# Mixer steps: rectified keys and attention divisor made on ScalarE, reciprocals one place later

**Profile.** The page is one execution under the profiler, slowest core; times in us unless marked ns, Lnnn a source line. Parts: engine busy times, 40 slices in busy tenths (PEclk is TensorE's granted clock), DMA queues, the critical chain, the costliest instruction groups (busy, mean ns, idle before and its releaser), DMA issues. The chain is left out here.

```text
span 5062.3 us, 106063 instructions
## 1 busy us (share of the span) xinstructions
PE 4198.0 (83%) x16426; PEld 2347.8 (46%) x16427; DVE 3760.5 (74%) x8164; ACT 3190.2 (63%) x10234; POOL 3444.4 (68%) x3493
## 2 busy tenths in 40 slices
PE   4888898788888888678888888888888888874898
PEld 3666555566666666522222222222222222254566
DVE  7666666788889888667877787888887888747223
ACT  5454433377777777367777777777777777774221
POOL 4777777777777777777777777777777777703500
PEclk9999999999999999889999999999999999995899
DMA  4444444444444444366666676667666766750000
GB/s 134 137 155 157 149 151 148 148 131 134 132 134 134 132 133 133 106 190 195 204 197 197 196 202 197 203 200 202 201 201 196 201 201 201 198 168 1 29 17 26
DMA packets 496922, 781.30 MB, mean 154 GB/s; under 512 B 165704, under 2 KB 269768, under 8 KB 496845
## 3 DMA queue, kind: packets, MB, share of 16 engines
q1 hardware_dynamic: 337100, 339.03, 25.5%
q0 software_dynamic: 159744, 441.38, 25.5%
HBM read 518.04 MB, written 262.02 MB: 154 GB/s over the span
## 5 line engine op out<-in xcount | busy, mean ns | idle before, releaser
L1248 POOL DMA_INDIRECT region_c<-y_d,scratch x1712 | 1742.4, 1018 | 545.2 <-issue 397.7
L1379 PE MATMUL ring<-region_c,scratch 128*128 128x512 f32 x3424 | 1723.1, 626 | 333.7 <-DVE region_c L1315 333.5
L545 POOL DMA_INDIRECT sorted_d<-scratch x1616 | 1590.3, 984 | 551.0 <-issue 499.6
L1047 PE MATMUL ring<-scratch 128*128 128x256 f32 x3232 | 902.6, 404 | 245.8 <-DVE scratch L636 153.0
L1379 PEld LDWEIGHTS ring<-region_c,scratch 128*128 128x128 f32 x3424 | 587.2, 191 | 973.4 <-issue 973.4
L1331 ACT ACTIVATE bank<-region_c,scratch 128x64 f32<-128x64 f32 x3424 | 957.1, 302 | 55.0 <-DMA region_c<-y_d,scratch 54.9
L1340 ACT ACTIVATE acc<-ring x857 | 505.0, 589 | 569.5 <-PE ring L1379 544.0
L1047 PEld LDWEIGHTS ring<-scratch 128*128 128x128 f32 x3232 | 579.1, 194 | 515.6 <-DVE scratch L636 221.8
L1277 DVE TENSOR_TENSOR region_c<-region_c,scratch 128x512 f32<-128x512 f32 x428 | 296.7, 693 | 452.9 <-DMA region_c<-y_d,scratch 452.8
L1331 ACT ACTIVATE scratch<-region_c,scratch 128x64 f32<-128x64 f32 x1712 | 573.6, 335 | 0.0
L1294 DVE TENSOR_TENSOR region_c<-region_c,scratch 128x768 f32<-128x768 f32 x428 | 422.5, 987 | 0.0
(11 more groups left out here) (316 smaller groups left out, 6262.1 us busy)
## 6 DMA issues: line engine op xcount, KB each, us to landing
scratch<-sorted_d SPq DMA_DIRECT2D x856, 262.0 KB, 3.4
region_c<-y_d,scratch POOLq DMA_INDIRECT x1712, 3.2
sorted_d<-scratch POOLq DMA_INDIRECT x1616, 2.6
region_c<-conv_d SPq DMA_DIRECT2D x49, 384.0 KB
conv_d<-acc SPq DMA_DIRECT2D x72, 256.0 KB
scratch<-in_a_dram SPq DMA_DIRECT2D x101, 64.0 KB
y_d<-acc SPq DMA_DIRECT2D x49, 128.0 KB
sc_d<-acc SPq DMA_DIRECT2D x49, 128.0 KB
```

The source lines that it names most:

```text
L545: pool.indirect_dma_start(e.sorted_d, bass.IndirectOffsetOnAxis(ap=idx[:, slot:slot + 1], axis=0), rows[:, slot], None).then_inc(put[slot] ...
L1047: mm = pe.matmul(bank_w[s][:, k * D:(k + 1) * D], h2T[h][:, q * P:(q + 1) * P], w3z[:, k], start=True, stop=True)
L1248: pool.indirect_dma_start(y[k][:, t], None, e.y_d, bass.IndirectOffsetOnAxis(ap=pay[k][:, t, DST:DST + 1].bitcast(U32), axis=0)).then_inc( ...
L1379: mm = pe.matmul(e.ring[:, bass.ds(now, 512)], hot[k][:, t], msg[k][:, t], start=False, stop=(t % 2 == 1), skip_group_check=True)
```

**Timings so far.**

| | before |
|---|---|
| median of 3 runs | 5063.02 us |
| profiled execution: its own time | 5064.16 us |
| profiled execution: span | 5062.3 us |
| TensorE busy / granted clock | 4198.0 us (83%) / 0.961 |
| VectorE busy | 3760.5 us (74%) |
| ScalarE busy | 3190.2 us (63%) |
| GpSimd busy | 3444.4 us (68%) |
| scatters of the first phase (L545) | 1616, mean 984 ns |

**Computes.**

```python
t2 = logmap0(proj(ai, c), c)                       # = cat * kap, one factor kap for each node
qkv3 = jnp.transpose(t2, (1, 2, 0)).reshape(N, g, 3 * DIM, L)      # g = 16 groups, DIM = 32
q, k, v = jnp.split(qkv3, 3, axis=2)
q = jax.nn.relu(q)
k = jax.nn.relu(k)
vk = jnp.einsum('ngdl,ngel->ngde', v, k)
out = jnp.einsum('ngde,ngdl->ngdl', vk, q)         # = v * q * sum(k)
out = out / (jnp.sum(v, -1, keepdims=True) + ATT_EPS)              # L = 1: the sum is v itself
```

**Patch.** The rectified keys (`kr`) and the divisor (`den` = v * kap + 1e-15) leave VectorE's list and become two ScalarE activations, at places 10 and 15. The three reciprocals of parts of `den` move from places 15, 17, 19 to 17, 19, 21, and `attention` from 21 to 22; ScalarE's square of its result moves from 24 to 25. A semaphore `mix_act` counts the two activations; the separate count of when `cat` is free is dropped, and other counts take its place. A one-column tile holds the constant 1e-15.

```diff
--- before.py
+++ after.py
@@ -386,6 +386,7 @@
     squares_o = mixr.take(GROUPS * DIM // 2).bitcast(BF16)
     mixed_o = mixr.take(D)
     o2 = st[:, 9]
+    tiny = mixr.take(1)
 
     S = e.sem
     c_ld, c_iota, c_rdy = S("edge_w_ld"), S("edge_iota"), S("edge_const")
@@ -413,10 +414,10 @@
 
     mw_ld, mw_rdy = S("mix_w_ld"), S("mix_w_ready")
     h_in, h_rdy, m_done, m_out, nrm = (S(n) for n in ("mix_in", "h_ready", "mix_product", "mix_copied", "mix_norm"))
-    m_sq, mv, cat_used, att_rdy, t_done, o2_rdy, aT, res, r_out, r_st = (S(n) for n in (
-        "mix_squares", "mix_vec", "cat_used", "att_ready", "att_transposed", "att_square", "attT_ready", "res_done",
+    m_sq, mv, mix_a, att_rdy, t_done, o2_rdy, aT, res, r_out, r_st = (S(n) for n in (
+        "mix_squares", "mix_vec", "mix_act", "att_ready", "att_transposed", "att_square", "attT_ready", "res_done",
         "res_copied", "res_stored"))
-    LINKS = 13
+    LINKS = 11
     TALLY = 44
     UNITS = NCH * (FULL + 1)
 
@@ -718,6 +719,7 @@
                     dve.wait_ge(bn_v, 4)
                     dve.tensor_tensor(e.bn[:, 1], gb[:, 1], t1, ALU.subtract).then_inc(bn_v, 1)
                 if j == 6:
+                    dve.memset(tiny, MIN_NORM).then_inc(mw_rdy, 1)
                     dve.wait_ge(mw_ld, 16 * 3)
                     for c in range(NCH):
                         dve.tensor_scalar(wbd[:, c], wbd[:, c], dw[:, c:c + 1], None, ALU.mult).then_inc(mw_rdy, 1)
@@ -779,7 +781,6 @@
 
                 dve.wait_ge(m_out, 4 * t + 4)
                 free(dve, att_rdy, t)
-                mark(dve.tensor_scalar(kr, qkv[:, :, 1], 0.0, None, ALU.max))
                 mark(dve.scalar_tensor_tensor(out=qv, in0=qkv[:, :, 0], scalar=0.0, in1=qkv[:, :, 2], op0=ALU.max,
                                               op1=ALU.mult))
 
@@ -787,23 +788,19 @@
 
                 dve.wait_ge(nrm, t + 1)
                 mark(dve.tensor_scalar(r2, r2, MIN_NORM, None, ALU.max))
+                dve.wait_ge(mv, LINKS * t + 3)
+                mark(dve.reciprocal(r2, r2))
                 dve.wait_ge(mv, LINKS * t + 4)
-                mark(dve.reciprocal(r2, r2))
+                mark(dve.tensor_scalar(r2, r2, ATANH_MAXN, 1.0, ALU.mult, ALU.min))
                 dve.wait_ge(mv, LINKS * t + 5)
-                mark(dve.tensor_scalar(r2, r2, ATANH_MAXN, 1.0, ALU.mult, ALU.min))
-                dve.wait_ge(mv, LINKS * t + 6)
                 mark(dve.tensor_tensor(kap, r2[:, 0:1], r2[:, 1:2], ALU.min))
-                dve.wait_ge(mv, LINKS * t + 7)
-                mark(dve.tensor_scalar(den, qkv[:, :, 2], kap, MIN_NORM, ALU.mult, ALU.add))
-                dve.wait_ge(mv, LINKS * t + 8)
-                dve.sem_inc(cat_used, 1)
 
             def attention(t):
 
-                dve.wait_ge(mv, LINKS * t + 11)
+                dve.wait_ge(mv, LINKS * t + 9)
                 mark(dve.scalar_tensor_tensor(out=qv, in0=qv, scalar=kap, in1=den, op0=ALU.mult, op1=ALU.mult))
                 mark(dve.tensor_scalar(ks, ks, kap, kap, ALU.mult, ALU.mult))
-                dve.wait_ge(mv, LINKS * t + 13)
+                dve.wait_ge(mv, LINKS * t + 11)
 
                 free(dve, t_done, t)
                 free(dve, o2_rdy, t)
@@ -815,16 +812,17 @@
                 if place == 10:
                     keys_values(t)
                 if place == 11:
-                    dve.wait_ge(mv, LINKS * t + 1)
+                    dve.wait_ge(mix_a, 2 * t + 1)
                     mark(dve.tensor_reduce(ks, kr, AX.X, ALU.add))
                 if place == 13:
                     factor(t)
-                if place in (15, 17, 19):
-
-                    n = (place - 15) // 2
+                if place in (17, 19, 21):
+
+                    n = (place - 17) // 2
+                    dve.wait_ge(mix_a, 2 * t + 2)
                     part = den[:, (0, 6, 11)[n]:(6, 11, GROUPS)[n]]
                     mark(dve.reciprocal(part, part))
-                if place == 21:
+                if place == 22:
                     attention(t)
 
             def rest(n, j):
@@ -969,7 +967,8 @@
                     bank, at, w = ((wide, 0, 512), (narrow, 512, 256), (wide, 768, 512), (narrow, 1280, 256))[n]
                     act.wait_ge(m_done, 4 * t + (n + 1))
                     if n == 0:
-                        free(act, cat_used, t)
+                        free(act, mv, LINKS * (t - 1) + 1)
+                        free(act, mix_a, 2 * t)
                     act.activation(cat[:, at:at + w], bank[:, 0:w], ACT.Copy).then_inc(m_out, 1)
                 if place == 6:
                     act.wait_ge(m_out, 4 * t + 2)
@@ -977,6 +976,12 @@
                 if place == 9:
                     act.wait_ge(m_out, 4 * t + 4)
                     square(1).then_inc(m_sq, 1)
+                if place == 10:
+                    free(act, mv, LINKS * (t - 1) + 2)
+                    act.activation(kr, qkv[:, :, 1], ACT.Relu).then_inc(mix_a, 1)
+                if place == 15:
+                    act.wait_ge(mv, LINKS * t + 6)
+                    act.activation(den, qkv[:, :, 2], ACT.Identity, scale=kap, bias=tiny).then_inc(mix_a, 1)
                 if place == 11:
                     act.wait_ge(m_sq, t + 1)
 
@@ -987,7 +992,7 @@
                 if place == 27:
                     act.wait_ge(t_done, t + 1)
                     act.activation(attT.rearrange("p a b -> p (a b)"), wide[:, :], ACT.Copy).then_inc(aT, 1)
-                if place == 24:
+                if place == 25:
                     act.wait_ge(att_rdy, t + 1)
                     act.activation(squares_o, att, ACT.Square, accum_out=col(o2, t)).then_inc(o2_rdy, 1)
                 if place == 31:
@@ -1129,7 +1134,7 @@
 
                     bank, chunks = ((wide, range(4)), (narrow, range(4, NCH)))[place - 5]
                     if isinstance(t, int) and t == 0:
-                        pe.wait_ge(mw_rdy, NCH)
+                        pe.wait_ge(mw_rdy, NCH + 1)
                     pe.wait_ge(m_out, 4 * t + (place - 4))
                     for c in chunks:
                         mm = pe.matmul(bank[:, c % 4 * P:(c % 4 + 1) * P], hb[:, c], wbd[:, c], start=True, stop=True)
```

**Forecast.** GpSimd's scatters were taken to pace the mixer's steps, which cost them some 0.60 us each, about 29 us over 49 tiles. About 0.4 us a step back, 0.4 x 49 = 20 us, gave 5044 us, range 5030 to 5064 us.

**Effect.** New time over old: 0.9929, so faster.

The changed kernel takes 5023.33 us (median of 4 runs, 5020.28 to 5030.34) against 5061.52 us before (median of 4 runs, 5052.22 to 5067.36): a ratio of 0.9929, 95% interval 0.9914 to 0.9944, so about 36 us less by the ratio (the medians lie 38 us apart). The profiled execution took 5026.30 us.

A forecast was written before the change was run, and what follows sets the result against it.

The forecast's parts named there:

- That GpSimd's scatters pace the mixer's steps, and VectorE's and ScalarE's time does not: In the mixer, nearly gapless scatters set the step, 20.85 us; VectorE, busy for 0.90, and ScalarE, for 0.77, do not.
- That the lengthening hangs on the two operations that leave VectorE (0.47 us at the keys): Mixer scatters starting as the keys end lose 0.47 us in nearly every step, those starting inside the divisor 0.26 in a few.
- 0.4 of the 0.6 us a step given back, 20 us: The mixer costs GpSimd some 0.60 us a step; about 0.4 was expected back over 49 tiles, 20 us.
- That nothing outside the mixer changes (unsaid, but in the sum): Behind and ahead of the mixer no gain was counted; the forecast held only the mixer's 20 us.
- ScalarE's two operations are absorbed: In the mixer ScalarE gains about 1.1 us a tile; its scaled rows come some 0.5 us later, which the scatters can spare.
- The way to slower, ScalarE's rows late by 0.5 us a step: In the mixer ScalarE's later rows release a scatter late, 25 us in all, 5088 us; chance of slower 0.07.

**Why the prediction was wrong.**

The prediction was 5044 us with a range of 5030 to 5064 us; the time is 5023.3 us. The way was right, the size was too small by half (19 us where about 36 were measured), and the reason given for it named the wrong operation.

- **That GpSimd's scatters pace the mixer's steps, and VectorE's and ScalarE's time does not.** Right. The 32.7 us by which the mixer's scatters exceed 0.96 us each fell to 10.4 us, and the mixer's time fell by 22.8 us, from 1026.0 to 1003.2 us. A useless reduction of 0.6 us a step added to VectorE in the changed kernel cost nothing (5026.0 us, mixer 1000.8 us).
- **That the lengthening hangs on the two operations that leave VectorE (0.47 us at the keys).** This step failed. The long scatter was held by the product that follows the keys: it began 0.09 us before the scatter started and ran 0.59 us into it. With the keys left on VectorE and only put behind the product the mixer took 13.3 us less; with the keys alone taken off VectorE it took 12.6 us less. What counts is how far into a scatter the product still runs: 0.59 us before, 0.25 us in both of these kernels. The prediction saw a scatter that starts as the keys end, put its lengthening down to them, and left the next operation out of the rows. For the divisor it was right: that operation itself stood across a start and cost 0.25 us in 23 of 49 steps.
- **0.4 of the 0.6 us a step given back, 20 us.** The size is near, 22.8 us, though partly by luck: the 0.47 us went away for another reason than the one it rested on, and it would have come back had the shorter list settled with another such product across a start. With the keys back on VectorE and only the divisor moved, 68 scatters were lengthened behind another product (L615), 24 us in all, and the mixer took only 8.6 us less than before.
- **That nothing outside the mixer changes (unsaid, but in the sum).** This is the term that put the time outside the range. With the mixer's 22.8 us alone the time would be some 5040 us, inside the range. Some 13 us of the timed 36 lie behind the mixer, in a gather phase whose lines are the same (2258.2 us in place of 2274.9 in the two traces). Such a gain needs no faster mixer: the kernel before with eight one-column fills put once at the end of VectorE's first-phase list, its mixer as slow as ever (1028.5 us), took 21 us less; twelve copies at the end of ScalarE's list did nothing (ratio 1.0000). By their timed medians all five kernels in which the length of VectorE's first-phase list changed, either way, gained 13 to 22 us more than their first phase did; both in which it did not gained none. These remainders are uncertain by 5 to 9 us each, and in the single profiles of two of the five the gather phase was as long as before.
- **ScalarE's two operations are absorbed.** Right: its waits for TensorE in 400 us of the mixer fell from 92 to 52 us, and the pauses between scatters beyond the usual 0.3 us came to 1.4 us over the mixer, against 1.7 us before.
- **The way to slower, ScalarE's rows late by 0.5 us a step.** It did not come about, by the same pauses.

The main cause of the outcome, then: in the mixer, scatters on GpSimd no longer begin in the midst of a VectorE operation that holds them back, 22.8 of about 36 us. The lengthening follows from where such an operation stands at the scatter's start, and in the eight traces of this case every scatter of the mixer that took over 0.09 us too long, 614 in all, obeys it within 0.04 us. In the gather phase the lengthening of the gathers is the whole difference as well: beyond 0.946 us each they took 122.8 us in sum before and 106.2 us after, 16.7 us less. What fell is what two long products on VectorE cost them (128x768, 0.95 and 0.99 us, L1284 and L1294 of the kernel before): 80 gathers and 51.9 us before, 45 gathers and 29.0 us after; behind the shorter product L1277 it rose by some 6 us. What stays open is why these meet otherwise when VectorE's first-phase list has another length, or whether the length is what matters: that it shifts where later instructions lie in memory is a guess that no run here tests, and only one added length was tried on VectorE.

**What to carry to other kernels.**

Where GpSimd issues DMAs back to back and paces a stage, look at what VectorE is doing at the start of each lengthened one: an operation with two SBUF operands, or a wide one with one SBUF operand and scalars, that stands across that start costs what is left of it. Order VectorE's list so that reductions, reciprocals and operations that read PSUM stand there. Here swapping two neighbours gave over half of what moving work to another engine gave in the mixer (13.3 of 22.8 us) and 11 of 36 us of the whole time, and by such a swap one should begin. Look at the trace again after each edit, as the place of every operation shifts. And before a gain is booked to an edit, put an edit that does nothing, on the same engine, beside it: here eight useless fills were worth 21 us.

**What the runs showed of the hardware.**

- An indirect DMA that GpSimd issues (a scatter 0.96 us, a gather 0.946 us) takes longer by what is left, less 0.13 us, of a VectorE operation with two SBUF operands, or a 512-wide one with one SBUF operand and scalars, that is under way at its start. In the gather phase before, 310 gathers took over 0.06 us too long behind the message product L1277: mean overlap 0.356 us, mean lengthening 0.227 us, correlation 1.0.
- The operation must have begun some 0.1 us ahead to be sure of it: with 0.22 us or more of it left, 421 of 421 scatters of the eight mixers were then lengthened, 185 of 238 where it had begun 0.03 to 0.10 us ahead, none of 26 with less.
- In the mixer an operation of these kinds that begins inside the DMA leaves it alone (1503 cases in the eight traces, none over 0.05 us too long) and is not itself held (0.68 us for the product, as ever). Where two long products followed each other without a gap, a gather that the first one held waited for the second too: two gathers before took 1.61 and 1.62 us too long, with 1.74 and 1.75 us to the second product's end.
- The offset between VectorE's list, which waits for landed scatters, and GpSimd's scatters settled anew when VectorE's list changed length. Forecasts from the old offset missed in two of four runs: where the product was forecast to lengthen a scatter by 0.1 to 0.2 us it lengthened none, and where by 0.45 us, it did by 0.10 us in 17 of 49 steps.
- Unused one-column fills on VectorE, 0.1 us each and run once, came with a later phase 14 us shorter, of 2275 us, in its one profile, and with a kernel 21 us faster by the timed runs.
